# Far products of older blocks over four PSUM banks at once, ScalarE's spreading moved to block ends, and products of zeros left out of a gated delta-rule recurrence

## The diff under test

Three edits in one. The older blocks' far products are made for all four banks in turn, and all of them behind the waits that only banks 0 and 1 had. ACT's two halves of spreading for block k + 1 move from x = 4 and x = 5 of block k to its last group and to the first group of block k + 1. `add_zeros` and both its calls go.

```diff
--- before.py
+++ after.py
@@ -1078,6 +1078,10 @@
                     if n and x % PER_CHUNK == 0:
                         copy_out(n // PER_CHUNK - 1)
                         squares(n // PER_CHUNK - 1)
+                    if x == 0 and n:
+                        spread_far(k, range(8, 16))
+                    if n == 1:
+                        spread_far(0, range(8, 16))
                     if n > PER_CHUNK and x % PER_CHUNK == 1:
                         inverse_root(n // PER_CHUNK - 1)
                     if n > PER_CHUNK and x % PER_CHUNK == 3:
@@ -1087,12 +1091,11 @@
                     if x == PER_BLOCK - 1 and k < BLOCKS - 1:
                         copy_pack(packed_u[0][:, 0:4])
                         packs[0] += 1
-                    if n == 0 or (x == 4 and k < BLOCKS - 1):
-                        if n:
-                            weighed.wait(act, turn_index(n - 1))
-                        spread_far(0 if n == 0 else k + 1, range(0, 8))
-                    if n == 1 or (x == 5 and k < BLOCKS - 1):
-                        spread_far(0 if n == 1 else k + 1, range(8, 16))
+                    if n == 0:
+                        spread_far(0, range(0, 8))
+                    if x == PER_BLOCK - 1 and k < BLOCKS - 1:
+                        weighed.wait(act, turn_index(n - 1))
+                        spread_far(k + 1, range(0, 8))
                     if x == PER_BLOCK - 1 and k < BLOCKS - 1:
                         copy_far(k + 1)
                 copy_out(CHUNKS - 1)
@@ -1196,10 +1199,10 @@
                         ins = pe.transpose(target[:, i * P:(i + 1) * P], view[:, 4 * r + i], g_ident)
                     return ins
 
-                def far(k, sources, first=0, last=LANES // PACK, banks=range(PACK)):
+                def far(k, sources, first=0, last=LANES // PACK):
 
                     for w in range(first, last):
-                        for r in banks:
+                        for r in range(PACK):
                             part = slice(ROWS * r, ROWS * (r + 1))
                             for src in sources:
                                 tile = packed_u[0] if src == k - 1 else packed_u[1 + src]
@@ -1215,11 +1218,10 @@
                         if k:
                             far_laid[k + 1].wait(pe, 2 * (k + 1) * PACK)
                             turn_free()
-                            far(k + 1, range(k), banks=(2, 3))
                         q_lifted.wait(pe, lifts_before(n + 1))
                         reduced.wait(pe, reduced_before(n))
                         if k:
-                            far(k + 1, range(k), banks=(0, 1))
+                            far(k + 1, range(k))
                         u_aged.wait(pe, n + 1)
                         block_done.wait(pe, k + 1)
                         turn_free()
@@ -1247,15 +1249,8 @@
                             far_out.wait(pe, 2 * k - 1)
                     if level == 2:
                         weigh(n, 2, 0, True, False)
-                    if x in (1, 5, 6) and n // PER_BLOCK != 2:
-                        add_zeros(n, N)
                     turned_out.wait(pe, turn_index(n))
                     weighed.rise(weigh(n, level, NEWEST, level == 1, True))
-
-                def add_zeros(n, tokens):
-
-                    o = p_o[n // PER_CHUNK % 2][:, 0:tokens * LANES]
-                    pe.matmul(o, g_ident, bcast(between[0][:, 0, 0, LANES:2 * LANES], 1, tokens), start=False, stop=False)
 
                 def add_lifted(n):
 
@@ -1354,8 +1349,6 @@
                     if k:
                         for i in FAR_SLICES[x]:
                             add_far(k, i)
-                    if (x in (4, 5, 6) and k != 2) or n == 1:
-                        add_zeros(n, 2 * N)
                     sum_queries(n)
                     if n and x % PER_CHUNK == 0:
                         variance(m - 1)
```

## What the kernel has to compute

```python
B, T, D = (2, 128, 256)     # per core
H, DK, DV = (16, 128, 128)
def step(S, xs):
    q_t, k_t, v_t, a_t, b_t = xs
    Sk = jnp.einsum('bhvk,bhk->bhv', S, k_t)
    S = a_t[..., None] * S - (b_t[..., None] * (Sk - v_t))[..., None] * k_t[:, :, None, :]
    o_t = jnp.einsum('bhvk,bhk->bhv', S, q_t)
    return (S, o_t)
_, o = lax.scan(step, S0, (tfirst(q), tfirst(k), tfirst(v), tfirst(a), tfirst(beta)))
mu = o.mean(-1, keepdims=True)
var = ((o - mu) ** 2).mean(-1, keepdims=True)
o = (o - mu) * lax.rsqrt(var + 1e-05) * ln_g + ln_b
return (o * sigmoid(x @ Wg.T)).reshape(B_, T_, H * DV) @ Wo.T
...   # then cross attention, MLP, and a second layer with attention, cross attention and experts
```

## Baseline

| what | value |
|---|---|
| time, median of 3 runs | 760.38 us (758.59 to 760.73) |
| the profiled execution's own time | 756.95 us |
| its span on the slowest core (core 3) | 755.1 us (cores 748.6 to 755.1) |
| mean granted PE clock, core 3 | 0.833 |
| busy in the span: PE, DVE, ACT, POOL | 83%, 54%, 37%, 28% |
| the recurrence's groups, by the transposes of groups 0 and 30 | 137.9 to 363.2 us |
| granted clock in 192 to 235 us (block 1), 252 to 298 us (block 2) | 0.80, 0.76 |
| granted clock in 130 to 182 us (block 0), 321 to 372 us (block 3) | 0.80, 0.77 |
| granted clock in 298 to 312 us, 312 to 321 us (end of block 2) | 0.62, 0.50 |
| PE, DVE, ACT, POOL busy of the 43 us from 192 to 235 us | 34.2, 34.9, 17.0, 31.6 us |
| transposes of groups 13 and 14 (block 1, zeros added) start at | 225.93 and 234.22 us |
| transposes of groups 21 and 22 (block 2, none added) start at | 288.51 and 295.36 us |
| ACT's wait ahead of the first copy of group 17 (ended by PE) | 4.18 us |

### Its profile

One profiled execution on the slowest core, in us unless ns is written; L12 is line 12 of the kernel. 1 busy time (PEld: TensorE's weight loads), 2 busy tenths in 40 slices (PEclk: granted clock), 3 DMA queues, 4 the chain that ended last, 5 costly groups with the idle time before them and its releaser, 6 DMA issues. The chain is left out here.

```text
span 755.1 us, 10810 instructions; the slowest of 8 cores (748.6 to 755.1 us)
## 1 busy us (share of the span) xinstructions
PE 625.4 (83%) x3708; PEld 447.1 (59%) x3708; DVE 404.1 (54%) x1272; ACT 278.9 (37%) x790; POOL 213.5 (28%) x343
## 2 busy tenths in 40 slices
PE   2999998678878786988675898699789897199997
PEld 1777776437447545954464465488655554177775
DVE  3676665677885996178612565511264665232222
ACT  1566664435334425141413564521053463021110
POOL 0133336744874586072101190000100100000000
PEclk9999998796797877558776597989876899589999
DMA  4334341765221221011206920195000000000000
GB/s 116 111 110 149 122 148 56 128 104 140 85 77 35 85 85 56 24 62 56 111 1 111 184 74 1 27 362 198 1 1 1 1 2 2 25 0 1 1 0 15
DMA packets 29072, 54.06 MB, mean 72 GB/s; under 512 B 17973, under 2 KB 19895, under 8 KB 27960
## 3 DMA queue, kind: packets, MB, share of 16 engines
q1 hardware_dynamic: 29018, 53.37, 24.9%
HBM read 50.47 MB, written 1.44 MB: 69 GB/s over the span
## 5 line engine op out<-in xcount | busy, mean ns | idle before, releaser
L534 DVE SCALAR_TENSOR_TENSOR a_acc<-bank,a_scalars,a_acc 128x254 f32<-128x254 f32 (+2 forms) x144 | 59.1, 471 | 30.8 <-ACT a_acc L955 30.5
L1114 PE MATMUL bank<-a_xnT,a_wbuf 128*128 128x256 f32 x320 | 74.0, 387 | 0.0
L1114 PEld LDWEIGHTS bank<-a_xnT,a_wbuf 128*128 128x128 f32 x320 | 61.6, 194 | 9.6 <-issue 1.5
L1150 PEld LDWEIGHTS bank<-a_head,a_beta 128*128 128x128 f32 x256 | 44.0, 250 | 4.5 <-DVE a_head L706 3.0
L2121 DVE TENSOR_TENSOR e_hidden<-e_gated,bank 128x256 f32<-128x256 f32 x28 | 11.8, 420 | 63.6 <-PE bank L2182 63.6
L1150 PE MATMUL bank<-a_head,a_beta 128*128 128x128 f32 (+3 forms) x256 | 42.2, 322 | 1.5 <-DVE a_head L706 1.5
L2137 ACT ACTIVATE e_gated<-bank 128x256 f32<-128x256 f32 x28 | 10.8, 384 | 73.9 <-PE bank L2174 71.7
L769 POOL TENSOR_TENSOR a_head<-a_head,a_beta 128x256 f32<-128x256 f32 x16 | 12.9, 807 | 78.3 <-ACT a_head L973 78.3
L1189 PE MATMUL bank<-a_spread_near,a_xn 64*128 64x128 f32 (+1 forms) x128 | 25.3, 487 | 10.4 <-ACT a_xn L1014 10.4
L2188 PE MATMUL bank<-g_moe_down,e_hidden 128*128 128x256 f32 x112 | 31.4, 404 | 0.5 <-DVE e_hidden L2121 0.5
L2174 PE MATMUL bank<-e_xnT,w_moe_gate 128*128 128x256 f32 x112 | 30.7, 398 | 0.0
(11 more groups left out here) (319 smaller groups left out, 1508.3 us busy)
## 6 DMA issues: line engine op xcount, KB each, us to landing
a_rows<-near_groups SPq DMA_DIRECT2D x30, 512.0 KB, 3.8
a_wbuf<-in_a_w SPq DMA_DIRECT2D x16, 640.0 KB, 5.1
w_moe_gate<-in_e_wg SPq DMA_DIRECT2D x1, 3584.0 KB, 12.4
w_moe_up<-in_e_wu SPq DMA_DIRECT2D x1, 3584.0 KB, 24.0
g_moe_down<-in_e_wd SPq DMA_DIRECT2D x1, 3584.0 KB, 33.5
a_far_dots<-in_m_codes SPq DMA_DIRECT2D x8, 384.0 KB, 5.7
w_moe_gate<-in_m_scales SPq DMA_DIRECT2D x24, 128.0 KB, 8.7
a_dots<-in_a_wo SPq DMA_DIRECT2D x1, 2048.0 KB, 7.6
```

Of the source, the lines that this page charges most:

```text
L534: conv_step.rise(dve.scalar_tensor_tensor(acc[p][:, c, :, late:], bank[:, :, 0:T - late], scalar(h, 4 * c + j), acc[p][:, c, :, late:], AL ...
L1114: ins = pe.matmul(o, w[:, c, i * P:(i + 1) * P], xnT[:, c, :], start=(c == 0), stop=(c == KT - 1))
L1150: return pe.matmul(o, centring, rhs, start=first, stop=last)
```

## Measured

New time over old: 0.975, so faster.

The changed kernel takes 740.23 us, the median of four runs (739.91 to 742.26), where the kernel before took 759.99 us beside it (758.59 to 760.73): a ratio of 0.975, with a 95% interval of 0.972 to 0.977. A fifth run, of 786.53 us, had one die at a lower clock; such slow runs are left out of every median and ratio in this document. The profiled execution took 739.95 us, with spans of 730.3 to 738.0 us against 748.6 to 755.1 us before.

What follows compares the result with a forecast made beforehand. The recurrence was taken as a chain through PE, ACT and DVE, at block ends PE alone. 5.8 + 8.5 + 6 - 4 = 16 us, of which 13 us was kept for GpSimd's sake: 747 us, range 738 to 757 us.

Steps and rivals of the forecast that it cites:

- Far products: Ends of blocks 1 and 2: older products over four banks instead of two in turn save 1.4 + 4.4 = 5.8 us.
- Spreading: Eight activations ahead of copies PE waits for: moving them gives 7.5 us in blocks 1 and 2, perhaps 1 in block 0.
- Zeros: Blocks 0, 1 and 3: dropping 38 instructions saves 6 us; a lower clock at block 1's end costs about 4 us.
- GpSimd: Busy 31.6 of 43 us in block 1, it becomes the one waited for, cutting the gain from 16 to 13 us.
- The strongest counter-case: Without zeros, blocks 0, 1 and 3 run at clock 0.5 instead of nearly 0.8: about 778 us; slower had chance 0.07.

## Looking back

### Why the prediction held in its time, and where its terms missed

The forecast was 747 us, 13 us below the kernel before, with 738 to 757 us as its range; the kernel took 740.23 us, 19.8 us below 759.99 us. The main cause of the outcome is two parts of the change together: ScalarE's spreading taken out from ahead of the copies that TensorE waited for, and the older far products spread over four PSUM banks. Alone they gave 17.0 and 15.4 us, together 23.1 us (764.14 to 741.03 us). The third part, the products of zeros left out, gave 5.4 us alone and nothing that can be seen beside the other two. Inside the whole change, undoing the far products cost 8.1 us and undoing the spreading 5.0 us. The intervals of the two overlap; in the traces the recurrence got 7.2 and 2.4 us longer, which speaks for the far products as the larger part there.

**Far products, forecast 5.8 us (4.4 at the end of block 2, 1.4 at the end of block 1).** The rate was right. At half clock (0.50, 1.2 GHz) 128 instructions took 13.21 us in two pairs of banks and 7.23 us in four; at full clock (1.00, 2.4 GHz) 64 took 3.40 and 2.01 us. The forecast's 7.4 us for the older products of block 2 was met by 7.23 us, and the whole end of block 2 lost 4.8 us. At the end of block 1 the gain of 1.4 us did not show, as the older products took 3.08 us instead of 3.40 us, partly at half clock. What the forecast did not see is what the form can be worth at a kept clock: with it alone, block 2's end took 10.1 us instead of 20.3 us on all eight cores.

The Trainium skill, "TensorE: Matmul & The Clock Gate", in "Measured speedup vs the span model", has four 32-row products side by side 3.07 times as fast as one after another, for 512 columns. The traces agree in kind: four strips against two gave 1.7 times (3.40 to 2.01 us) and 1.8 times (13.21 to 7.23 us) for 64 columns in float32.

**Spreading, forecast 8.5 us (7.5 in blocks 1 and 2, 1 in block 0).** This is an under-sized term for the move alone. TensorE's waits for the two copies shrank by 7.6 us with this part alone, just as the forecast read them (2.16 to 0.36 us ahead of group 13), and the new places cost nothing. But blocks 1 and 2 lost 12.4 us with it: behind the shorter wait the clock was higher, and on five of eight cores the work from group 13 to group 14 took 5.35 us at clock 1.00, where it had taken 8.31 us at 0.59. Block 0 gained nothing, where 1 us had been guessed. Beside the other two parts, the move was worth 5.0 us.

**Zeros, forecast 6 us gained and 4 us given back by the clock, 2 us net.** Alone they gave 2.8 us in the traces and 5.4 us in the median. The 6 us were three blocks at 2 us each: block 1 lost 3.7 us, block 3 0.1 us, and block 0 got 0.7 us longer. The 4 us were to be lost at block 1's end, which together with the far products' 1.4 us there makes 2.6 us longer. Its direction came true, with 2.1 us longer for the zeros alone and 1.4 us longer for the whole change, where the clock there fell from 0.98 to 0.53 on core 6. The reason was half wrong. The forecast had the zeros keep the clock of block 1's end up; yet the newest products of that end ran at half clock (3.69 us) on every core with the zeros there, once spreading and far products were changed, and the whole end at full clock on seven of eight cores without the zeros, with the spreading in its old place and the far products over four banks.

**GpSimd, 3 us taken off as it would come to be waited for.** Not borne out: over the whole recurrence TensorE waited 2.8 us for GpSimd before and 2.2 us after (means of the cores), and no wait of VectorE or ScalarE for it shows.

**The strongest counter-case, 778 us with the clock at half in blocks 0, 1 and 3.** It did not come. On core 6 block 0's clock fell from 0.70 to 0.60, and its length stayed at 52 us, with TensorE busy 41.5 us there instead of 43.1 us; block 1's clock rose from 0.70 to 0.83.

The sum came near by misses that partly cancel. Set against the traces, blocks 1 and 2 had a forecast of 9.5 us and gave 13.1 us, and the two ends 1.8 us and 3.4 us; block 0 had 3 us and got 0.3 us longer, block 3 had 2 us and gave 1.0 us, and the 3 us taken off for GpSimd were not lost. That makes 17.2 us; the medians have 19.8 us, since the profiled execution of the kernel before, at 756.95 us, was 3.0 us quicker than its median. That the time lay within the range is in part luck.

What each part is worth depends on the clock, and each part also moves the clock, which the forecast priced for the zeros alone. Alone the parts add up to 38 us, and the whole gives 20 to 21 us; in the traces of the recurrence it is 23.9 us against 17.2 and 18.4 us. Where the spreading is moved, the clock has fallen before block 2's end or falls within it. That end ran at full clock throughout on 8 of 8 cores with the far products changed alone, on 4 of 8 with those and no zeros, on 1 of 8 with those and the spreading moved, and on none with all three. Block 1's end did so on 5, 7, 0 and (in two executions) 0 and 1 of 8 cores. Block 2's end costs 10.1 us at full clock and 15.6 us at half, so up to 5.5 us of the whole change's gain is lost there. What in the work ahead makes the clock fall is not settled: in one kernel, the same instructions on eight cores came out at either level.

The Trainium skill, "TensorE: Matmul & The Clock Gate", in "What's actually happening", says that "the default state is throttled, and activity releases the throttle". The end of block 2 does not show it: TensorE was busy 15.03 of 15.63 us there and the clock stayed at 0.50, as it was 0.54 in the kernel before with 19.57 of 20.17 us busy. By that rule alone the end of block 2 would have come up to full clock, and it did not. The measurement decides.

### What to carry to other kernels

Look for work of a side engine that stands in its queue ahead of a copy on the critical chain; the idle time of the waiting engine gives a first size of what moving it is worth, and no bound: here blocks 1 and 2 got shorter by 1.6 times that with the move alone (12.4 against 7.6 us), while beside the other two parts the whole kernel gained 5.0 us by it. Give products of 32 rows to all four row strips in turn, not to two at a time. When several parts each change how busy TensorE is, time them together as well as alone: here their sum was nearly twice what they gave together by the medians (38 against 21 us), and 1.3 to 1.4 times by the recurrence in the traces.

### What the runs showed of the hardware that was not expected

- In one execution of the kernel with spreading and far products changed and the zeros kept, with the same instructions on each core: the 128 older ones of block 2's end took 3.91 us on one core, 5.16 to 5.30 us on four and 7.23 or 7.24 us on three, by where the granted clock fell.
- Fifteen microseconds and more of nearly unbroken products of 32 rows and packing transposes stayed at clock 0.50 in the kernel after, in the same place where, with the far products changed alone, the clock was full and all was over in 10.1 us.
- Products of zeros bought no time, though block 0's clock was 0.71 with them and 0.60 without (means of the cores): with and without them the two fastest kernels stand at 741.03 and 741.49 us.
